# Attention steps in two equal halves, with 62-row max products, constant products ahead of the first step and a lead of 24 fills

**Trace summary.** The page is one execution under the profiler, slowest core; times in us unless marked ns, Lnnn a source line. Parts: engine busy times, 40 slices in busy tenths (PEclk is TensorE's granted clock), DMA queues, the critical chain, the costliest instruction groups (busy, mean ns, idle before and its releaser), DMA issues.

```text
span 798.3 us, 11734 instructions
## 1 busy us (share of the span) xinstructions
PE 677.8 (85%) x4283; PEld 368.0 (46%) x4283; DVE 578.9 (73%) x1105; ACT 405.4 (51%) x780; POOL 204.0 (26%) x242
## 2 busy tenths in 40 slices
PE   5398999999999999999978889917677698888992
PEld 3243333343334333333323667813246587466781
DVE  3688888888888988888616953348778877785332
ACT  1135877877777877778864212106645431421110
POOL 4243200000000000000110442444134575245152
PEclk9696999999999999999998999967899999999897
DMA  3220332222233346631000122120000000011314
GB/s 122 48 32 1 55 52 49 48 49 49 52 54 53 55 69 74 59 48 14 2 0 1 38 60 80 30 69 2 0 0 1 1 1 2 0 38 56 82 32 123
DMA packets 42992, 31.99 MB, mean 40 GB/s; under 512 B 10476, under 2 KB 38168, under 8 KB 42936
## 3 DMA queue, kind: packets, MB, share of 16 engines
q1 hardware_dynamic: 38360, 25.53, 17.7%
q0 software_dynamic: 2368, 4.41, 1.8%
q10 hardware_dynamic: 2208, 1.31, 0.6%
HBM read 12.74 MB, written 9.86 MB: 28 GB/s over the span
## 4 chain that ended last, share of the span: by engine, by line
PE 48%; DVE 22%; issue 11%; POOL 7%; ACT 6%; DMA 4%; SPq 1%; ACTq 0%; POOLq 0%; DVEq 0%
PE obank L1500 13%; PE ebank L1486 9%; PE mbank L1463 7%; PE tbank L1486 5%; DVE xbc L1042 5%; POOL y_dram L688 5%; DVE before L915 4%; ACT probs L1245 3%; DVE before L913 2%; PE mbank L1639 2%; PE mbank L1510 1%; PE obank L1581 1%; DVE y_dx L1095 1%; DVE negmax L812 1%; DMA gathered<-y_dram 1%
## 5 line engine op out<-in xcount | busy, mean ns | idle before, releaser
L812 DVE TENSOR_REDUCE negmax<-mbank 128x2 f32<-128x1024 f32 x256 | 302.5, 1221 | 39.9 <-PE mbank L1463 39.6
L1245 ACT ACTIVATE probs<-ebank 128x512 f32<-128x512 f32 x326 | 183.5, 609 | 53.1 <-PE ebank L1486 35.7
L1500 PE MATMUL obank<-probs,values 128*32 128x512 f32 x1024 | 137.3, 608 | 1.5 <-ACT probs L1245 0.9
L1486 PE MATMUL ebank<-qs,ks 64*128 64x512 f32 x326 | 131.8, 478 | 1.4 <-DMA qs<-maxrows 0.9
L1463 PE MATMUL mbank<-ks,qs 33*128 33x512 f32 x512 | 115.5, 437 | 15.2 <-DMA ks<-halves 13.3
L1245 ACT ACTIVATE probs<-tbank 128x512 f32<-128x512 f32 x170 | 103.8, 610 | 11.9 <-PE ebank L1486 7.9
L1486 PEld LDWEIGHTS ebank<-qs,ks 64*128 64x128 f32 x326 | 52.3, 186 | 89.8 <-ACT probs L1245 67.5
L1486 PE MATMUL tbank<-qs,ks 64*128 64x512 f32 x170 | 80.5, 474 | 1.3 <-ACT probs L1245 0.3
L1463 PEld LDWEIGHTS mbank<-ks,qs 33*128 33x128 f32 x512 | 52.2, 190 | 34.6 <-issue 15.4
L677 POOL DMA_INDIRECT sorted_dram<-xn,slot x32 | 38.9, 1216 | 67.6 <-DVE slot L900 60.3
L688 POOL DMA_INDIRECT y_dram<-y_sb,dest x42 | 39.4, 939 | 65.1 <-DVE y_sb L977 56.0
(11 more groups left out here) (245 smaller groups left out, 988.1 us busy)
## 6 DMA issues: line engine op xcount, KB each, us to landing
w<-in_L_ffn_W_dram SPq DMA_DIRECT2D x16, 256.0 KB, 4.4
qs<-halves SPq DMA_DIRECT2D x62, 64.0 KB
ks<-halves SPq DMA_DIRECT2D x62, 64.0 KB
sorted_dram<-zeros SPq DMA_DIRECT2D x2, 1120.0 KB, 11.9
y_dram<-y_sb SPq DMA_DIRECT2D x8, 256.0 KB, 2.4
gathered<-y_dram SPq DMA_DIRECT2D x8, 256.0 KB, 3.7
sorted_x<-sorted_dram SPq DMA_DIRECT2D x14, 129.0 KB, 2.4
x<-in_L_attn_a_x_dram SPq DMA_DIRECT2D x2, 512.0 KB, 5.8
```

The costliest lines, as they stand in the source:

```text
L812: dve.tensor_reduce(negmax[:, p % 2, :, h, i], mbank[:, max_item(m) % 2, :].rearrange("p (u n) -> p u n", u=2), AX.X, ALU.max, negate=True ...
L1245: act.activation(probs[:, s % PROB_RING, e % 2, e % 4 // 2 * HALF:(e % 4 // 2 + 1) * HALF], bank_of(item), ACT.Exp, scale=ATT_SCALE).then_ ...
L1486: pe.matmul(bank_of(item), ks[k, slot, i * P:(i + 1) * P], qs[k, slot, h * HALF:(h + 1) * HALF], start=True, stop=True).then_inc(s_efill, 1)
L1500: ins = pe.matmul(bank[6][q:q + VCOLS, :], values_flat[:, v:v + VCOLS], probs[:, s % PROB_RING, u, h * HALF:(h + 1) * HALF], start=(i == 0 ...
```

**Old kernel.**

| what | before |
|---|---|
| time, median of 3 runs | 800.54 us (799.03 to 800.79) |
| profiled execution's own time | 800.12 us |
| its span | 798.3 us |
| TensorE matmul busy | 677.8 us (85%) |
| VectorE busy | 578.9 us (73%) |
| ScalarE busy | 405.4 us (51%) |
| chain that ended last: TensorE, VectorE, ScalarE | 48%, 22%, 6% |
| busy in 200 to 250 us: TensorE, VectorE, ScalarE | 49.48, 44.65, 39.38 us |

**Computes.**

```python
scores = jnp.einsum('bqhd,bkhd->bhqk', q, k) / jnp.sqrt(jnp.asarray(HEAD_DIM, dtype=q.dtype))
attn = jax.nn.softmax(scores, axis=-1)
out = jnp.einsum('bhqk,bkhd->bqhd', attn, xv)
...
x = x + _L0_attn_a_ref(_layernorm(x, axis=-1), L0_attn_a_wq, L0_attn_a_wk, L0_attn_a_wv)
```

**Change tried.** The values products of a step are cut into two halves of 256 columns (8 products for 4), one behind the first fill and one behind the second; score products 2 and 3 now stand together between them. The fills multiply 62 rows for 33: the rows added are zero in qs, and the two rows of the maxima move from 33 and 34 to 62 and 63. LEAD goes from 22 to 24, FIRST_LEAD stays at 20. Seven products of constants of 256 columns, whose results are never read, go into obank: one behind each of the last five fills ahead of the first step, and two behind them.

```diff
 PROD = 4 * HD
-PAD_ROW = PROD
-MROW = PROD + 1
-MAX_K = PROD + 1
+MROW = 2 * PROD - 2
+MAX_K = MROW
...
-LEAD = 22
+LEAD = 24
...
+            def busy(n):
+                for _ in range(n):
+                    pe.matmul(bank[6][:, 0:HALF // 2], ident[:], cosT[:, 0:HALF // 2], start=True, stop=True)
...
-            def values_product(s):
+            def values_product(s, part):
                 p, i = s // BT, s % BT
-                pe.wait_ge(s_edone, exp_item(4 * s + 3) + 1)
-                if i == 0:
-                    past(pe, s_oc, p)
-                if s == 0:
-                    pe.wait_ge(s_pool, 4)
+                if part == 0:
+                    pe.wait_ge(s_edone, exp_item(4 * s + 3) + 1)
+                    if i == 0:
+                        past(pe, s_oc, p)
+                    if s == 0:
+                        pe.wait_ge(s_pool, 4)
+                first = part * HALF // 2
                 for u in range(2):
                     for h in range(HALVES):
                         q, v = VCOLS * (2 * u + h), ((2 * p + u) * BT + i) * UCOL
-                        ins = pe.matmul(bank[6][q:q + VCOLS, :], values_flat[:, v:v + VCOLS],
-                                        probs[:, s % PROB_RING, u, h * HALF:(h + 1) * HALF], start=(i == 0), stop=(i == BT - 1))
-                ins.then_inc(s_pv, 1)
+                        ins = pe.matmul(bank[6][q:q + VCOLS, first:first + HALF // 2], values_flat[:, v:v + VCOLS],
+                                        probs[:, s % PROB_RING, u, h * HALF + first:h * HALF + first + HALF // 2],
+                                        start=(i == 0 and part == 0), stop=(i == BT - 1 and part == 1))
+                if part == 1:
+                    ins.then_inc(s_pv, 1)
...
+                if m >= early_at(EARLY_FILLS - 1):
+                    busy(1)
+            busy(2)
             for s in range(ATT_STEPS + OUT_STEP - BT + 1):
...
                 for m in fills[0:1]:
                     max_scores(m)
+                if 1 <= s <= ATT_STEPS:
+                    values_product(s - 1, 0)
                 if s < ATT_STEPS:
                     scores(4 * s + 2)
+                    scores(4 * s + 3)
                 for m in fills[1:]:
                     max_scores(m)
-                if s < ATT_STEPS:
-                    scores(4 * s + 3)
                 if 1 <= s <= ATT_STEPS:
-                    values_product(s - 1)
+                    values_product(s - 1, 1)
```

**Forecast.** The prediction took VectorE to bound the attention steps; 18 to 24 us from steps, 2 to 4 us in all from clock and lead, against about 2 us at the end, made some 24 us less: 776 us, between 764 and 789.

**Outcome.** Run time went down by 1.0%.

The changed kernel takes 790.7 us (median of 4 runs, 789.99 to 793.9) where the kernel before took 800.66 us on the same chip. The ratio, an estimate with an interval and not the quotient of the two medians, is 0.9898, with a 95% interval of 0.9867 to 0.9929: about 1% faster, and less than half of what was forecast.

What follows compares the result with a forecast made beforehand.

Steps and rivals of the forecast that it cites:

- No engine is full in a step: Attention step: VectorE reduces two fills in 2.36 us, then idles 0.25 us for TensorE, which itself waits 0.41 us for ScalarE.
- even spacing ends that: Attention steps: evenly spaced fills let TensorE refill one slot while VectorE reduces the other; about 39.9 us of idling to win.
- VectorE then bounds the steps: Attention: steps with fills take 2.40 to 2.45 us instead of 2.61 in some 114 steps, 18 to 24 us less.
- The ends of pairs still interrupt: Attention: interruptions at pair ends keep steps at 2.40 to 2.45 us, above the 2.3 us of VectorE's reductions.
- Two more fills of lead: Attention: the longer lead takes away part of the wait for the maxima at each pair; 2 to 4 us in all.
- One more step without fills at the end: End of attention: one step more runs without fills to reduce, costing about 2 us.
- The constant products hold the clock: Start of attention: products of constants should hold the clock up, gaining some 2 to 3 us.
- the 62 rows cost nothing: Fills: multiplying 62 rows costs no time, because all rows stream at once.
- The rival way: Values products: unhidden doubled weight loads add 0.86 us a half, steps about 2.7 us, 811 us; chance of slower 0.09.

**Why the prediction was wrong.**

The forecast was 776 us, 24 us less, within 764 to 789 us; measured were 790.7 us. The direction was right, the size was not.

The main cause of the measured outcome: TensorE's own products filled the attention step before and fill it now, and the new order shortens them only a little. A step falls from 2.61 to 2.48 us, since the third and fourth score products, which took 0.23 and 0.47 us apart, take 0.43 as a pair, while the two halves of the values product take 1.14 us for 1.00. VectorE's wait of 0.25 us a step ends with that, but it was not what the step lost. With the change the 13 pairs behind the first two take 277.75 us instead of 285.22; with the step's old order and all the rest of the change they take 282.34. That TensorE sets the new step is shown by experiments; that it set the old one, and the account of 0.27 gained and 0.14 lost, is read from the two traces, and no run moves the score products alone.

1. *No engine is full in a step; the fills stand together behind the values product, VectorE waits 0.25 us a step for them, and even spacing ends that.* The spacing and the wait are right: the idle time ahead of the reductions fell from 39.9 to 25.1 us. That no engine is full is wrong. The prediction gave TensorE 0.41 us of waiting in a step, but these were idle time of a weight load that waited for ScalarE; its product took 0.24 us longer for it (0.47 for 0.23), and with that TensorE's products filled 2.60 of the 2.61 us.

2. *VectorE then bounds the steps, at 2.40 to 2.45 us, 18 to 24 us in all.* This is the step that failed, and it rests on the misreading in 1. TensorE's own work in the new order was never summed: a score pair, a fill and half a values product take 0.43 + 0.23 + 0.57 = 1.23 us, 2.47 us a step. A kernel in which VectorE reduces only half the keys keeps its half steps of 1.23 to 1.24 us, so VectorE is not the bound; one that leaves out a half of most values products has steps of 2.40 us, so TensorE is, with ScalarE's exponentials right behind. The step gives 0.13 us, some 15 us over 114 steps (0.13 x 114), and not all of that arrives: the 13 pairs are 104 steps and gave 7.47 us. A second values product in a step means a second switch back to the scores, and a score pair behind a values product takes 0.43 us where a fill pair of as many products behind scores takes 0.23: its weights load at 202.01 us, with its own product, not ahead of it, while the fills load theirs at 202.12 us with the score pair on the same rows still running. The Trainium skill, on its page "TensorE: Matmul & The Clock Gate" in the section "The mechanism", says that a weight load is pulled ahead of running products when it goes to other rows, or into a background weight buffer. The trace agrees in that there is no such overlap behind the values products, which use all 128 rows; the overlap at the fills, on the same rows, can only be the second case by this rule. No run here tests why the load behind a values product comes late.

3. *The ends of pairs still interrupt.* Named, but not as a new cost. Half a values product comes up sooner than the whole one did and waits 0.28 us for ScalarE's copy of obank, once in a pair.

4. *Two more fills of lead take away part of the wait for the maxima.* Right in mechanism: with the lead at 22 TensorE again waits 0.29 us a pair for the maxima that it transposes, and pairs take 21.29 instead of 21.1 us. But the longer lead also starts a pair's fills sooner after its loads may begin, and with the shorter steps some pairs wait for the loads of ks, VectorE up to 1.56 us. With the lead at 22 these waits are gone, and the 13 pairs take 276.79 us against 277.75. The two costs nearly cancel, where 2 to 4 us had been booked as gain.

5. *One more step without fills at the end, about 2 us.* The loss there is 2.73 us, but that the size is near is luck: it is the split. The last steps take 2.24 us for 1.96, because half a values product waits for the last exponential of the step before while the next score products stand behind it. With whole products in these steps alone they take 1.96 us again, and that stretch is back at 19.43 us (19.66 before), so the additional step by itself costs nothing there.

6. *The constant products hold the clock, 2 to 3 us; the 62 rows cost nothing.* The constants are about right in size: without them the clock falls for some 10 us and is back at 1.00 by 72 us, and the first two pairs take 45.15 us for 43.65 in the executions profiled. The kernel takes 792.74 us then; the ratios to the kernel before, 0.9925 and 0.9898, have overlapping intervals. The reading behind it was weak: in the 2 us window that it took VectorE worked 0.66 us at a clock of 0.50, but in the 10 us ahead of that window, at the same clock, 9.22 us. The rows do cost nothing, a fill takes 0.23 us with 62 rows as with 33, but they are what the start rests on. With 33 rows and the constants the runs lie anywhere from 787.7 to 828.1 us, and the profiled one has the clock at 0.50 until about 163 us. The halves alone, with neither, took 787.0 us once and 801.5 to 808.4 us three times. The prediction gave this part no price.

The rival way, that the doubled weight loads of the split make a half 0.86 us, did not come: a half takes 0.57 us, 0.14 us more a step than the undivided product's 1.00.

What stays open: 3.1 us of the 9.2 us in span lie behind the attention, in code that the change doesn't touch. That stretch took 382 to 387 us in the eight other kernels here, 385.15 with the change and 388.28 before, so it is not put down to the change. Why rows that hold zeros in one operand keep the clock was not tried further, and with the old order, the 62 rows and the constants the clock still fell once in the one execution profiled.

**What to carry to other kernels.**

Before booking the end of one engine's wait as gain, sum the other engines' own work in a step, in the old order and in the new: here TensorE had 2.60 us of work in the old step of 2.61, and the new bound came 0.13 us below the old step, not 0.16 to 0.21. Idle time of the weight load is not idle time of the products. A split that pays where two engines alternate costs where one of them has nothing to do; keep the undivided form in those steps. And after a reordering look at the granted clock of the start over several runs, for a stretch that used to recover may now stay low.

**What was unexpected of the hardware.**

TensorE at the granted clock of 0.50 (1.2 of 2.4 GHz) need not come back because it is busy. With 33-row fills it had products in flight for 28.00 of 28.00 us and then for 40.00 of 40.00 us, and the clock stayed at 0.50 until about 163 us; in the profile with 62-row fills and without the constant products it had returned by 72 us. Nor does the time in flight tell whether the clock falls. In the kernel with halves, constants and 33 rows the engine had been busy 7.96 of 8.00 us at 56 to 64 us and 3.21 of 4.00 us at 64 to 68 us, and the clock fell at 68 us; in the full change, which differs from it only in its 62 rows, it had been busy 7.99 and 3.21 us, and the clock stayed at 1.00. The added rows are zero in one operand and change no result and no product's length. Each of these kernels was profiled once, and half of the 33-row kernel's twelve runs stayed below 800 us, so with 33 rows the long fall is frequent and not certain.
